# Layer 1's scan: y of head pairs interleaved, exponentials reordered, the last column in its own buffer, sums prepared two steps ahead

## The chip, the core and the metric

The kernel runs on one core of one Trainium2 chip, as one launch. The core has TensorE (PE in the profile, with its weight loads shown apart as PEld), VectorE (DVE), ScalarE (ACT), GpSimd (POOL) and SyncE (SP), each with a queue of its own, tied together by semaphores. The metric is the device time of one execution in microseconds (us), the median over runs. "Span" is the time from the first to the last instruction of the one execution that was profiled.

## The reference, cut to what matters

Eight sublayers follow each other, each with a residual or a projection and a layer norm, over x of 4 batches, 1024 tokens and 128 channels. The change is in the second part of layer 1's first sublayer, a state-space block. Its reference, for one token sequence:

```python
h = jax.nn.silu(conv)                       # 256 channels = 4 heads x 64
dt = jax.nn.softplus(dt_raw + dt_bias)      # one per token and head
A = -jnp.exp(A_log)
A_bar = jnp.exp(A[None, None, :] * dt)
Bu = Bh[:, :, :, None, :] * (dt[..., None, None] * xh[..., None])
# states[t] = A_bar[t] * states[t-1] + Bu[t], per head a 64 x 64 state
_, states = jax.lax.associative_scan(_binary_op, (A_bar[..., None, None], Bu), axis=1)
y = jnp.einsum('bthpn,bthn->bthp', states, Ch).reshape(b, T, D_INNER)
y = y * jax.nn.silu(gate)
y = y @ w_out
return residual + y
```

## The kernel before, in words

All work is in 32-bit floats here. The recurrence is computed in chunks of 128 tokens (P). There are 8 chunks (`NC_`) and 4 batches (`B`), so 32 steps; step n is chunk `ck` of batch `j`, n = 4 ck + j, with the batch running fastest. The first and the last chunk are written out, and the six between run in a hardware loop (`over_chunks`). Layer 1's scan is one block: it starts when the projections are done and ends before the layer norm, with no other work beside it.

A step n does this. The names are the tile names of the profile, with the prefix l1s.

- `stage` (GpSimd): four copies of the chunk's inputs into `acol`, `hs`, `bs`, `ts`, which have one slot per batch.
- `prepare` (TensorE): running sums of the log decay, `run` (four matmuls, each 128x128) and its column form `mid` (`col`), two transposes of h (`htok`), and `gram` = B·C. `run` and `mid` have two slots, q = j % 2. It signals `sums`.
- VectorE: four subtractions make `gap` = run − col, then a copy and a subtraction make `wgap`; this signals `gaps`.
- `finish` of step n − 2 (VectorE): multiply the state by the chunk's total decay (the last column of `into`), multiply y by the gate into `ys`, add TensorE's `delta` to the state; this signals `gated`.
- VectorE: `gm` = gram · mask, `hd` = h · dt.
- ScalarE: three exponentials, `decay` (128x512) of `gap`, `wcol` (128x4) of `wgap`, `into` (64x512) of `run`; each signals `raised`.
- VectorE: `hw` = hd · wcol, then `mix` = decay · gm (128x512), which signals `mixed`. GpSimd meanwhile: `cs` = into · C (64x512), which signals `pool_mixed`.
- TensorE: y. For each of 4 heads one matmul `mix`·`hd` (contraction over 128 rows) starts a 64-row part of `res` and one matmul `cs`·`state` (contraction over 64 rows) completes it; heads 0 and 2 land in output rows 0 to 63, heads 1 and 3 in rows 64 to 127. Then `delta` (`hw`·`ts`, 256 columns), which signals `y_ready`.
- `project` of step n − 1 (TensorE, `fin`), and `add` of step n − 3 (VectorE, into `x_tok`).

The order on each engine is the order of the code: TensorE does prepare(n+1), y(n), project(n−1). VectorE does gap(n), finish(n−2), gm, hd, hw, mix(n), add(n−3). GpSimd does stage(n+1), cs(n). ScalarE's three exponentials of step n wait for `gaps` of n, for `gated` up to n − 2 (the finish that stands in the same step) and for y(n−2). GpSimd's cs(n) and VectorE's hw(n) both wait until `raised` counts all three exponentials of step n, of which `into` is the last.

Of the kernel before, what the change touches and what calls it, by code (L numbers as in the profile page):

```python
# [16 lines left out]
P = 128  # L17
# [962 lines left out]
def layer1_attn(nc, keep, a):  # L980
# [8 lines left out]
    with ExitStack() as st:  # L989
# [171 lines left out]
        with ExitStack() as st2:  # L1161
# [20 lines left out]
            staged, sums, gaps = c2.sem("staged"), c2.sem("sums"), c2.sem("gaps")  # L1182
            raised, mixed, pool_mixed = c2.sem("raised"), c2.sem("mixed"), c2.sem("pool_mixed")
            y_ready, gated, out_ready, added = c2.sem("y_ready"), c2.sem("gated"), c2.sem("out_ready"), c2.sem("added")
            hd_sem, state_sem, zeroed = c2.sem("hd_sem"), c2.sem("state_sem"), c2.sem("zeroed")
            NS = 4

# [11 lines left out]
            with nc.Block() as block:  # L1199

                @block.gpsimd
                def _(pool):
                    def stage(ck, j):
                        pool.wait_ge(y_ready, ck * B + (j + 1))
                        at = ck * P + j * S
                        nc.gpsimd.tensor_copy(acol[:, j], adt[:].rearrange("p t h -> p (t h)")[:, ds(ck * H + j * NC_ * H, H)]).then_inc(staged, 1)
                        nc.gpsimd.tensor_copy(hs[:, j], hT[:, :, ds(at, P)]).then_inc(staged, 1)
                        nc.gpsimd.tensor_copy(bs[:, j], bT[:, ds(at, P)]).then_inc(staged, 1)
                        nc.gpsimd.tensor_copy(ts[:, j], tok[:].rearrange("p t m -> p (t m)")[:, ds(ck * TM + (j * NC_ * TM + H), DS)]).then_inc(staged, 1)

                    def chunk(ck, first, last):
                        for j in range(B):
                            if not (last and j == B - 1):
                                stage(ck if j < B - 1 else ck + 1, (j + 1) % B)

                            pool.wait_ge(raised, (ck * B + j) * 3 + 3)
                            pool.wait_ge(y_ready, ck * B + (j + 3))
                            nc.gpsimd.tensor_tensor(cs[:, j % 2], into[:, j % 2],
                                                    cT[:, ds(ck * P + j * S, P)].unsqueeze(1).to_broadcast([DS, H, P]),
                                                    ALU.mult).then_inc(pool_mixed, 1)  # L1220

                    stage(0, 0)
                    over_chunks(pool, chunk)

                @block.tensor
                def _(pe):
                    pe.sem_inc(y_ready, B)
                    pe.sem_inc(mixed, 2)
                    pe.sem_inc(added, 2)
                    pe.sem_inc(gated, 2)  # L1230
                    pe.wait_ge(zeroed, 1)

                    def project(ck, j):
                        pe.wait_ge(gated, ck * B + (j + 3))
                        pe.wait_ge(added, ck * B + (j + 1))
                        for f in range(F2):
                            ins = nc.tensor.matmul(fin[:, j % 2, 0:D], ys[:, j % 2, f], w_out[:, f], start=(f == 0), stop=(f == F2 - 1))
                        ins.then_inc(out_ready, 1)

                    def prepare(ck, j):  # L1240

                        q = j % 2
                        pe.wait_ge(staged, (ck * B + j) * NS + NS)
                        pe.wait_ge(mixed, ck * B + (j + 1))
                        for h in range(H):
                            nc.tensor.matmul(run[:, q, h], acol[:, j, h:h + 1].to_broadcast([P, P]), keep.upto[:], start=True, stop=True)
                        nc.tensor.matmul(col(q), keep.upto[:], acol[:, j], start=True, stop=True)
                        for f in range(F2):
                            nc.tensor.transpose(htok(q)[:, f * P:(f + 1) * P], hs[:, j, f], keep.ident[:])
                        nc.tensor.matmul(gram(q), bs[:, j], cT[:, ds(ck * P + j * S, P)], start=True, stop=True).then_inc(sums, 1)  # L1250

                    def chunk(ck, first, last):
                        for j in range(B):
                            q = j % 2
                            if not (last and j == B - 1):
                                prepare(ck if j < B - 1 else ck + 1, (j + 1) % B)
                            pe.wait_ge(mixed, ck * B + (j + 3))
                            pe.wait_ge(pool_mixed, ck * B + (j + 1))
                            pe.wait_ge(gated, ck * B + (j + 1))
                            for h in range(H):  # L1260
                                f, o = divmod(h * HD, P)
                                out = yT(q, f)[o:o + HD]
                                nc.tensor.matmul(out, hd[:, q, h * HD:(h + 1) * HD], mix[:, q, h], start=True, stop=False)
                                nc.tensor.matmul(out, state[:, j, h * HD:(h + 1) * HD], cs[:, q, h], start=False, stop=True)
                            nc.tensor.matmul(delta(q), ts[:, j], hw[:, q], start=True, stop=True).then_inc(y_ready, 1)
                            if not (first and j == 0):
                                project(*back(ck, j, 1))

                    prepare(0, 0)
                    over_chunks(pe, chunk)  # L1270
                    project(NC_ - 1, B - 1)

                @block.scalar
                def _(act):
                    def chunk(ck, first, last):
                        for j in range(B):
                            q = j % 2
                            act.wait_ge(gaps, ck * B + (j + 1))
                            act.wait_ge(gated, ck * B + (j + 1))
                            act.wait_ge(y_ready, ck * B + (j + 3))  # L1280
                            nc.scalar.activation(decay[:, q], gap[:, q], ACT.Exp).then_inc(raised, 1)
                            nc.scalar.activation(wcol[:, q], wgap[:, q], ACT.Exp).then_inc(raised, 1)
                            nc.scalar.activation(into[:, q], run[0:DS, q], ACT.Exp).then_inc(raised, 1)

                    over_chunks(act, chunk)

# [1 line left out]
                def _(dve):  # L1288
                    nc.vector.memset(state[:], 0.0).then_inc(zeroed, 1)

                    def finish(ck, j):

                        q = j % 2
                        dve.wait_ge(y_ready, ck * B + (j + 1 + B))
                        last = into[:, q, :, P - 1:P].to_broadcast([DS, H, HD])
                        st_ = state[:, j].rearrange("n (h p) -> n h p", h=H)
                        nc.vector.tensor_tensor(st_, st_, last, ALU.mult).then_inc(state_sem, 1)
                        nc.vector.tensor_tensor(ys[:, q], res[:, q, 0:DI].rearrange("p (f t) -> p f t", f=F2),
# [10 lines left out]
                    def chunk(ck, first, last):  # L1309
                        for j in range(B):  # L1310
# [7 lines left out]
                            if not (first and j < 2):  # L1318
# [2 lines left out]
                            d = dt[:].rearrange("p t h -> p (t h)")[:, ds(ck * H + j * NC_ * H, H)]  # L1321
                            nc.vector.tensor_tensor(hd[:, q].rearrange("p (h d) -> p h d", h=H), htok(q).rearrange("p (h d) -> p h d", h=H),
                                                    d.unsqueeze(2).to_broadcast([P, H, HD]), ALU.mult).then_inc(hd_sem, 1)
                            dve.wait_ge(raised, (ck * B + j) * 3 + 3)
                            dve.wait_ge(hd_sem, (ck * B + j) * 2 + 2)
                            nc.vector.tensor_tensor(hw[:, q].rearrange("p (h d) -> p h d", h=H), hd[:, q].rearrange("p (h d) -> p h d", h=H),
                                                    wcol[:, q].unsqueeze(2).to_broadcast([P, H, HD]), ALU.mult)
# [1895 lines left out]
```

## Time and profile before

| | |
|---|---|
| median of 3 runs | 2873.64 us (2871.42 to 2875.64) |
| the profiled execution's own time | 2874.93 us |
| its span | 2873.2 us |
| busy over the whole span | PE 2270.8 us (79%), DVE 1835.1 (64%), ACT 1342.9 (47%), POOL 562.4 (20%) |
| the scan, from its first copy to its last add | about 1254 to 1463.5 us |
| its matmuls `l1s_res<-l1s_mix` | 128, first at 1263.5, last at 1458.2 us |

The shares of the whole span mix eight sublayers with different limits. What the scan is limited by has to be read inside its 210 us, and since the 32 steps are alike, from one step. In the rows below a timeline row is: start us, duration us, engine, line, operation, output <- inputs, shape, count of merged instructions, and in brackets how long the engine had been idle and what released it. A 32-bit matmul appears as two records. "issue" as releaser is time in which the engine waited for nothing that the profile shows.

### The profile page before, as it was taken

Reading aid. Unit: us, or ns where it says so; the run is one execution under the profiler, and the core shown is the slowest. Engines: PE = TensorE matmul, PEld = TensorE weight load, DVE = VectorE, ACT = ScalarE, POOL = GpSimd, SP = SyncE. Lnnn points to the kernel's source line nnn. Section 1 sums busy time; section 2 is a strip of 40 time slices with the busy share of each in tenths; the row PEclk is TensorE's granted clock in tenths of the full one; section 3 lists DMA queues with packets and bytes.
Section 4 is the critical chain, followed back from the end, with each engine's and each line's share of the span. In section 5 each row is a group of like instructions: output and inputs, shape, how many; then the busy total and the mean of one; then the engine's idle time right before and its main releaser. Section 6 shows DMA issues by size and latency. Waiting matters only on the chain. (4 is left out here: it accounts for less than half of the span.)

```text
span 2873.2 us, 62458 instructions
## 1 busy us (share of the span) xinstructions
PE 2270.8 (79%) x20701; PEld 1281.0 (45%) x20702; DVE 1835.1 (64%) x3507; ACT 1342.9 (47%) x2442; POOL 562.4 (20%) x820
## 2 busy tenths in 40 slices
PE   3599999999976997659957759999994898643352
PEld 2133333333344775336635545555552465322242
DVE  4799999999974334278852677777776333575602
ACT  2388888888842333532213237777773132201021
POOL 2222222222210000024410002222221400320074
PEclk9699999999997998869969889999997999875576
DMA  2211111111110000000014000000004111003024
GB/s 70 82 34 34 34 33 34 33 33 34 32 53 30 0 0 0 7 1 0 0 59 157 1 13 20 18 18 18 18 18 123 39 38 36 25 5 88 3 41 78
DMA packets 98648, 97.61 MB, mean 34 GB/s; under 512 B 15520, under 2 KB 72332, under 8 KB 98316
## 3 DMA queue, kind: packets, MB, share of 16 engines
q1 hardware_dynamic: 90892, 88.13, 10.5%
q0 software_dynamic: 7680, 8.53, 1.7%
q8 instruction: 40, 0.66, 0.1%
q14 instruction: 36, 0.29, 0.0%
HBM read 63.71 MB, written 24.53 MB: 31 GB/s over the span
## 5 line engine op out<-in xcount | busy, mean ns | idle before, releaser
L873 DVE TENSOR_REDUCE l0h_negmax<-l0h_s 128x1 f32<-128x1024 f32 x528 | 633.6, 1222 | 53.1 <-PE l0h_s L790 25.7
L860 ACT ACTIVATE l0h_pT<-l0h_s 128x512 f32<-128x512 f32 x1024 | 556.0, 595 | 166.9 <-PE l0h_s L798 166.8
L2137 DVE TENSOR_REDUCE l2a_negmax<-l2a_sc 128x1 f32<-128x1024 f32 x256 | 310.1, 1216 | 136.5 <-PE l2a_sc L2039 136.5
L2117 ACT ACTIVATE l2a_pT<-l2a_sc,l2a_negmax 128x1024 f32<-128x1024 f32 x256 | 285.7, 1116 | 112.9 <-DVE l2a_negmax L2137 112.8
L798 PE MATMUL l0h_s<-l0h_qs,l0h_ks 112*32 112x512 bf16 x4096 | 336.2, 389 | 0.0
L809 PE MATMUL l0h_mix<-l0h_pT,l0h_vs 128*32 128x256 f32 x4096 | 312.2, 381 | 0.0
L2039 PE MATMUL l2a_sc<-l2a_qT,l2a_kT 64*128 64x512 f32 x512 | 256.2, 619 | 1.3 <-ACT l2a_qT L2103 1.3
L2039 PE MATMUL l2a_sc<-l2a_qT,l2a_kX 64*128 64x512 f32 x512 | 254.4, 619 | 0.0
L790 PE MATMUL l0h_s<-l0h_ks,l0h_qs 32*128 32x512 bf16 x1056 | 208.7, 393 | 25.3 <-DMA l0h_qs<-l_query_parts 18.1
L752 POOL TENSOR_TENSOR l0h_qs<-l0h_diag,l0h_mcut 16x1024 bf16<-16x1024 bf16 x65 | 138.4, 2129 | 293.8 <-DVE l0h_mcut L883 293.8
L798 PEld LDWEIGHTS l0h_s<-l0h_qs,l0h_ks 112*32 112x32 bf16 x4096 | 99.2, 93 | 180.5 <-ACT l0h_pT L860 106.2
L436 DVE SCALAR_TENSOR_TENSOR x_tok<-l0fex_res,l0f_comb,x_tok 128x128 f32 x256 | 72.1, 345 | 157.8 <-PE l0fex_res L385 157.8
L2003 POOL TENSOR_TENSOR l2a_vs<-l2a_xv,l2a_share 128x128 f32<-128x128 f32 x256 | 102.1, 399 | 359.3 <-DVE l2a_share L2150 359.3
L790 PEld LDWEIGHTS l0h_s<-l0h_ks,l0h_qs 32*128 32x128 bf16 x1056 | 49.7, 91 | 245.9 <-issue 209.7
L2051 PEld LDWEIGHTS l2a_out<-l2a_pT,l2a_vs 128*32 128x32 f32 x4096 | 103.9, 109 | 97.3 <-issue 69.0
L414 ACT ACTIVATE l0fex_hid<-l0fex_raw 128x512 f32<-128x512 f32 x128 | 76.4, 597 | 148.6 <-PE l0fex_raw L374 148.6
L2051 PE MATMUL l2a_out<-l2a_pT,l2a_vs 128*32 128x128 f32 x4096 | 138.6, 276 | 1.0 <-POOL l2a_vs L2003 1.0
L385 PEld LDWEIGHTS l0fex_res<-l0f_w,l0fex_hid 128*128 128x128 f32 x1024 | 123.1, 192 | 26.9 <-issue 26.9
L809 PEld LDWEIGHTS l0h_mix<-l0h_pT,l0h_vs 128*32 128x32 f32 x4096 | 124.4, 110 | 23.9 <-issue 0.7
L374 PE MATMUL l0fex_raw<-x_T,l0f_w 128*128 x256 | 122.1, 605 | 14.7 <-PEq L361 14.7
L385 PE MATMUL l0fex_res<-l0f_w,l0fex_hid 128*128 128x128 f32 x1024 | 123.4, 275 | 0.0
L2039 PEld LDWEIGHTS l2a_sc<-l2a_qT,l2a_kX 64*128 64x128 f32 x512 | 85.9, 186 | 60.9 <-issue 37.0
(669 smaller groups left out, 3602.7 us busy)
## 6 DMA issues: line engine op xcount, KB each, us to landing
l0h_qs<-l_query_parts SPq DMA_DIRECT2D x402, 32.0 KB
l2a_kX<-l2a_kT SPq DMA_DIRECT2D x64, 128.0 KB, 2.3
l0h_ks<-l_key_parts SPq DMA_DIRECT2D x268, 16.0 KB
l0h_ks<-l_key_parts SPq DMA_DIRECT2D x134, 32.0 KB
l1f_w<-in_L_ffn_e_W SPq DMA_DIRECT2D x1, 4096.0 KB
l1f_wg<-in_L_ffn_e_Wg SPq DMA_DIRECT2D x1, 4096.0 KB
l_query_parts<-l0p_parts SPq DMA_DIRECT2D x8, 384.0 KB, 2.5
l_key_parts<-l0p_parts SPq DMA_DIRECT2D x8, 384.0 KB, 2.4
```

The lines of the kernel that those rows point to most:

```text
L374: ins = nc.tensor.matmul(raw[0:rows[f], place], up(u, f), x, start=True, stop=True)
L385: ins = nc.tensor.matmul(result(u % 2, j), hid[0:w.shape[0], u % 2, f, j * P:(j + 1) * P], w, start=(f == 0), stop=(f == nf - 1))
L752: nc.gpsimd.tensor_tensor(qs[M:FULL, r].rearrange("p (t q) -> p t q", q=P), diag[M:FULL], mcut[M:FULL].unsqueeze(1).to_broadcast([FULL - M ...
L790: ins = nc.tensor.matmul(s1[:, t % 2, o * GW:(o + 1) * GW], qs[group, r, t * P:(t + 1) * P], ks[group, r, o * GW:(o + 1) * GW], start=True ...
L798: ins = nc.tensor.matmul(s2[k * V1:(k + 1) * V1, o], ks[0:FULL, r, t * P + k * V1:t * P + (k + 1) * V1], qs[0:FULL, r, o * GW:(o + 1) * GW ...
L809: ins = nc.tensor.matmul(mix[k * V1:(k + 1) * V1, q, 0:QB], vs[:, q, t], pT[:, t % TR, k * QB:(k + 1) * QB], start=(t == 0), stop=(t == QT ...
L860: nc.scalar.activation(pT[:, t % TR, o * GW:(o + 1) * GW], s2[:, o], ACT.Exp, scale=INV).then_inc(exp_done, 1)
L873: nc.vector.tensor_reduce(negmax[:, q, 0, t:t + 1], s1[:, t % 2], AX.X, ALU.max, negate=True).then_inc(max_done, 1)
L2039: ins = nc.tensor.matmul(sc[:, slot, half * GW:(half + 1) * GW], keys, qT[rows, r], start=True, stop=True)
L2051: ins = nc.tensor.matmul(out[g * VP:(g + 1) * VP, half * P:(half + 1) * P], vs[:, i, j], pT[:, i, j * P:(j + 1) * P], start=(kt == 0 and h ...
L2117: nc.scalar.activation(pT[:, kt % RING], sc[:, slot], ACT.Exp, bias=negmax[:, slot:slot + 1], accum_out=total[:, kt % RING:kt % RING + 1]) ...
L2137: nc.vector.tensor_reduce(negmax[:, slot:slot + 1], sc[:, slot], AX.X, ALU.max, negate=True).then_inc(max_done, 1)
```

## The change

It has four parts.

1. TensorE, y: the two heads that share an output tile (`f`) go together, first both `mix`·`hd` matmuls, then both `cs`·`state` matmuls.
2. TensorE and GpSimd: `prepare` and `stage` run two steps ahead and not one, and prepare(n+2) stands behind y(n), ahead of project(n−1).
3. ScalarE: the exponentials of a step come as `into`, `at_end`, `decay`, `wcol`; `into` signals `entered`, for which cs(n) waits, and hw(n) waits for `decay` and `wcol`. The wait for `gated` is one step looser.
4. `at_end`, a new exponential of the last column of `run` (64x4), goes to a buffer with a slot per batch, which `finish` reads in place of the last column of `into`.

```diff
@@ GpSimd
-                            if not (last and j == B - 1):
-                                stage(ck if j < B - 1 else ck + 1, (j + 1) % B)
-
-                            pool.wait_ge(raised, (ck * B + j) * 3 + 3)
+                            if not (last and j >= B - 2):
+                                stage(ck if j < B - 2 else ck + 1, (j + 2) % B)
+
+                            pool.wait_ge(entered, ck * B + (j + 1))
...
-                    stage(0, 0)
+                    for j in range(2):
+                        stage(0, j)
@@ TensorE
-                            if not (last and j == B - 1):
-                                prepare(ck if j < B - 1 else ck + 1, (j + 1) % B)
...
-                            for h in range(H):
-                                f, o = divmod(h * HD, P)
-                                out = yT(q, f)[o:o + HD]
-                                nc.tensor.matmul(out, hd[:, q, h * HD:(h + 1) * HD], mix[:, q, h], start=True, stop=False)
-                                nc.tensor.matmul(out, state[:, j, h * HD:(h + 1) * HD], cs[:, q, h], start=False, stop=True)
+                            for f in range(F2):
+                                pair = [(f * (P // HD) + o, yT(q, f)[o * HD:(o + 1) * HD]) for o in range(P // HD)]
+                                for h, out in pair:
+                                    nc.tensor.matmul(out, hd[:, q, h * HD:(h + 1) * HD], mix[:, q, h], start=True, stop=False)
+                                for h, out in pair:
+                                    nc.tensor.matmul(out, state[:, j, h * HD:(h + 1) * HD], cs[:, q, h], start=False, stop=True)
                             nc.tensor.matmul(delta(q), ts[:, j], hw[:, q], start=True, stop=True).then_inc(y_ready, 1)
+                            if not (last and j >= B - 2):
+                                prepare(ck if j < B - 2 else ck + 1, (j + 2) % B)
                             if not (first and j == 0):
                                 project(*back(ck, j, 1))
@@ ScalarE
                             act.wait_ge(gaps, ck * B + (j + 1))
-                            act.wait_ge(gated, ck * B + (j + 1))
                             act.wait_ge(y_ready, ck * B + (j + 3))
+                            if not (first and j == 0):
+                                act.wait_ge(gated, ck * B + j)
+                            nc.scalar.activation(into[:, q], run[0:DS, q], ACT.Exp).then_inc(entered, 1)
+                            nc.scalar.activation(at_end[:, j], run[0:DS, q, :, P - 1], ACT.Exp).then_inc(ended, 1)
                             nc.scalar.activation(decay[:, q], gap[:, q], ACT.Exp).then_inc(raised, 1)
                             nc.scalar.activation(wcol[:, q], wgap[:, q], ACT.Exp).then_inc(raised, 1)
-                            nc.scalar.activation(into[:, q], run[0:DS, q], ACT.Exp).then_inc(raised, 1)
@@ VectorE
                         dve.wait_ge(y_ready, ck * B + (j + 1 + B))
-                        last = into[:, q, :, P - 1:P].to_broadcast([DS, H, HD])
+                        dve.wait_ge(ended, ck * B + (j + 1))
+                        last = at_end[:, j].unsqueeze(2).to_broadcast([DS, H, HD])
...
-                            dve.wait_ge(raised, (ck * B + j) * 3 + 3)
+                            dve.wait_ge(raised, (ck * B + j) * 2 + 2)
```

How the change moves instructions is seen best in two places. First TensorE, in the written-out first chunk. Before, from the last two matmuls of y(0) over prepare(2) to the first heads of y(1):

```order
L1263 MATMUL l1s_res<-l1s_mix,l1s_hd 64x128
L1264 MATMUL l1s_res<-l1s_cs,l1s_state 64x128
L1265 MATMUL l1s_res<-l1s_hw,l1s_ts 64x256
L1246 MATMUL l1s_run<-upto,l1s_acol 128x128 x4
L1247 MATMUL l1s_mid<-l1s_acol,upto 128x4
L1249 MATMUL l1s_mid<-ident,l1s_hs 128x128 x2
L1250 MATMUL l1s_mid<-l1a_cT,l1s_bs 128x128
L1263 MATMUL l1s_res<-l1s_mix,l1s_hd 64x128
L1264 MATMUL l1s_res<-l1s_cs,l1s_state 64x128
L1263 MATMUL l1s_res<-l1s_mix,l1s_hd 64x128
L1264 MATMUL l1s_res<-l1s_cs,l1s_state 64x128
```

After, the whole of y(1), then prepare(3), project(0) and the start of y(2):

```order
L1264 MATMUL l1s_res<-l1s_mix,l1s_hd 64x128 x2
L1266 MATMUL l1s_res<-l1s_cs,l1s_state 64x128 x2
L1264 MATMUL l1s_res<-l1s_mix,l1s_hd 64x128 x2
L1266 MATMUL l1s_res<-l1s_cs,l1s_state 64x128 x2
L1267 MATMUL l1s_res<-l1s_hw,l1s_ts 64x256
L1249 MATMUL l1s_run<-upto,l1s_acol 128x128 x4
L1250 MATMUL l1s_mid<-l1s_acol,upto 128x4
L1252 MATMUL l1s_mid<-ident,l1s_hs 128x128 x2
L1253 MATMUL l1s_mid<-l1a_cT,l1s_bs 128x128
L1240 MATMUL l1s_fin<-l1a_w_out,l1s_ys 128x128 x2
L1264 MATMUL l1s_res<-l1s_mix,l1s_hd 64x128 x2
```

Of the matmuls of one y, eight rows that alternate in the tile shape have become four rows of two; the sums (`run`, `mid`) now stand between y and the projection, and the projection (`fin`) stands directly ahead of the next y. Before, it stood directly behind y, ahead of the sums.

Second ScalarE, the start of its first chunk. Before:

```order
L1281 ACT_TABLE_LOAD
L1281 ACTIVATE l1s_decay<-l1s_gap 128x512
L1282 ACTIVATE l1s_wcol<-l1s_wgap 128x4
L1283 ACTIVATE l1s_into<-l1s_run 64x512
L1281 ACTIVATE l1s_decay<-l1s_gap 128x512
```

After:

```order
L1287 ACT_TABLE_LOAD
L1287 ACTIVATE l1s_into<-l1s_run 64x512
L1288 ACTIVATE l1s_at_end<-l1s_run 64x4
L1289 ACTIVATE l1s_decay<-l1s_gap 128x512
L1290 ACTIVATE l1s_wcol<-l1s_wgap 128x4
L1287 ACTIVATE l1s_into<-l1s_run 64x512
```

`into`, on which GpSimd's `cs` depends, has moved from the end of a step's exponentials to their head, and one small exponential has come in behind it.

## Rows read from the trace of the kernel before

**Rows 1.** Windows view, a stretch in mid-scan: each engine's busy time, PEclk last.
```profile
core 0: us, PE busy (x) PEld busy (x) DVE busy (x) ACT busy (x) POOL busy (x), PEclk, DMA share, GB/s
1300.00:1400.00 100.00, 95.92 (x593) 61.91 (x594) 83.67 (x226) 19.51 (x49) 45.75 (x82) 1.00 0.00 0
```

**Rows 2.** Waits, 1290 to 1450 us: who waited for whom, total us, times, longest.
```profile
ACT l1s_decay L1281 <- DVE l1s_state L1301: 127.5, 26, 4.9
POOL l1s_cs L1218 <- ACT l1s_into L1283: 86.6, 26, 3.4
DVE l1s_hw L1326 <- ACT l1s_into L1283: 24.6, 26, 1.0
PEld l1s_res L1263 <- DVE l1s_mix L1328: 11.5, 27, 0.5
```

**Rows 3.** Timeline, one step in mid-scan on DVE, ACT and POOL.
```profile
1335.82 0.63 ACT L1281 ACTIVATE l1s_decay<-l1s_gap 128x512 f32<-128x512 f32 x1 [4.95 <-DVE l1s_state L1301]
...
1336.45 0.57 ACT L1283 ACTIVATE l1s_into<-l1s_run 64x512 f32<-64x512 f32 x1
...
1337.15 0.43 DVE L1326 TENSOR_TENSOR l1s_hw<-l1s_hd,l1s_wcol 128x256 f32<-128x256 f32 x1 [0.97 <-ACT l1s_into L1283]
...
1337.28 1.42 POOL L1218 TENSOR_TENSOR l1s_cs<-l1s_into,l1a_cT 64x512 f32<-64x512 f32 x1 [3.39 <-ACT l1s_into L1283]
1337.49 1.76 DVE L1328 TENSOR_TENSOR l1s_mix<-l1s_decay,l1s_gm 128x512 f32<-128x512 f32 x1
...
1338.65 0.64 POOL L1206 COPY l1s_acol<-l1a_adt 128x4 f32 x1
1339.17 0.28 DVE L1306 SCALAR_TENSOR_TENSOR x_tok<-x_tok,l1s_fin 128x128 f32 x1
...
1339.37 1.13 DVE L1314 TENSOR_SCALAR l1s_gap<-l1s_run,l1s_mid 128x128 f32<-128x128 f32 x4
...
1340.61 0.16 DVE L1317 TENSOR_TENSOR l1s_wgap<-l1s_run,l1s_wcol 128x4 f32<-128x4 f32 x1
...
1341.91 0.41 DVE L1322 TENSOR_TENSOR l1s_hd<-l1s_mid,l1a_dt 128x256 f32<-128x256 f32 x1
1341.95 0.63 ACT L1281 ACTIVATE l1s_decay<-l1s_gap 128x512 f32<-128x512 f32 x1 [4.92 <-DVE l1s_state L1301]
```

**Rows 4.** Timeline, TensorE in that step: y, delta, project, prepare, next y.
```profile
1339.31 0.43 PE L1263 MATMUL l1s_res<-l1s_mix,l1s_hd 128*64 128x128 f32 x2 [0.28 <-DVE l1s_mix L1328]
...
1342.19 0.65 PE L1265 MATMUL l1s_res<-l1s_hw,l1s_ts 128*64 128x256 f32 x2
...
1342.77 0.71 PE L1237 MATMUL l1s_fin<-l1a_w_out,l1s_ys 128*128 128x128 f32 x4
...
1343.32 1.06 PE L1246 MATMUL l1s_run<-upto,l1s_acol 128*128 128x128 f32 x8
...
1344.21 0.28 PE L1247 MATMUL l1s_mid<-l1s_acol,upto 128*128 128x4 f32 x2
...
1344.70 0.48 PE L1250 MATMUL l1s_mid<-l1a_cT,l1s_bs 64*128 x2
...
1345.43 0.43 PE L1263 MATMUL l1s_res<-l1s_mix,l1s_hd 128*64 128x128 f32 x2 [0.25 <-DVE l1s_mix L1328]
```

**Rows 5.** Timeline in layer 2: sixteen 32-column matmuls, then the next tile shape.
```profile
1901.69 1.08 PE L2051 MATMUL l2a_out<-l2a_pT,l2a_vs 128*32 128x128 f32 x32
...
1902.70 0.44 PE L2060 MATMUL l2a_side<-ident,l2a_outT 128*128 128x128 f32 x2
```

**Rows 6.** Groups view: count | busy us, mean ns. VectorE alone, 512 columns.
```profile
L1921 DVE TENSOR_TENSOR l1h_v_tok<-l1vpt_acc,l1vpt_bias 128x512 f32<-128x512 f32 x8 | 5.5, 692 | 11.2 <-PE l1vpt_acc L1908 11.2
```

**Rows 7.** Timeline, TensorE: y(0)'s first two matmuls, and the first of y(2), y(31).
```profile
1263.54 0.69 PE L1263 MATMUL l1s_res<-l1s_mix,l1s_hd 128*64 128x128 f32 x2 [1.53 <-DVE l1s_mix L1328]
...
1264.16 0.69 PE L1264 MATMUL l1s_res<-l1s_cs,l1s_state 64*64 64x128 f32 x2
...
1278.23 0.43 PE L1263 MATMUL l1s_res<-l1s_mix,l1s_hd 128*64 128x128 f32 x2
...
1454.97 0.43 PE L1263 MATMUL l1s_res<-l1s_mix,l1s_hd 128*64 128x128 f32 x2 [1.74 <-DVE l1s_mix L1328]
```

More of the change, by code:

```diff
@@ L1184, in layer1_attn @@
             y_ready, gated, out_ready, added = c2.sem("y_ready"), c2.sem("gated"), c2.sem("out_ready"), c2.sem("added")
+            at_end = c2.sb("at_end", [DS, B, H])
+            entered, ended = c2.sem("entered"), c2.sem("ended")
             hd_sem, state_sem, zeroed = c2.sem("hd_sem"), c2.sem("state_sem"), c2.sem("zeroed")
@@ L1259, in chunk @@
                             pe.wait_ge(gated, ck * B + (j + 1))
-                            for h in range(H):
-                                f, o = divmod(h * HD, P)
-                                out = yT(q, f)[o:o + HD]
-                                nc.tensor.matmul(out, hd[:, q, h * HD:(h + 1) * HD], mix[:, q, h], start=True, stop=False)
-                                nc.tensor.matmul(out, state[:, j, h * HD:(h + 1) * HD], cs[:, q, h], start=False, stop=True)
+                            for f in range(F2):
[4 more added lines that the diff above has]
+                                    nc.tensor.matmul(out, state[:, j, h * HD:(h + 1) * HD], cs[:, q, h], start=False, stop=True)
                             nc.tensor.matmul(delta(q), ts[:, j], hw[:, q], start=True, stop=True).then_inc(y_ready, 1)
+                            if not (last and j >= B - 2):
+                                prepare(ck if j < B - 2 else ck + 1, (j + 2) % B)
                             if not (first and j == 0):
                                 project(*back(ck, j, 1))
-                    prepare(0, 0)
+                    for j in range(2):
+                        prepare(0, j)
                     over_chunks(pe, chunk)
```

## The prediction

> **What bounds the kernel now.** The scan stands alone in its 210 us, so the whole-span shares say little. I read first the windows view of a stretch in mid-scan [rows 1]: TensorE is shown busy 95.9 of 100 us and VectorE 83.7, at a granted clock of 1.00 (2.4 GHz). Neither is idle, and a change that frees only one of them stops at the other. Second, the waits [rows 2]: ScalarE waits long for `l1s_state`, the last operation of finish, 127.5 us in 26 steps; GpSimd's cs waits for `into`; VectorE waits 24.6 us, 0.95 a step, for `into` before hw; TensorE's loads wait 11.5 us in all for mix. Third, one step in order of time [rows 3, 4], where the ring can be followed: finish ends, ScalarE runs decay, wcol and into in 1.2 us, VectorE idles 0.97 us until into is done and then does hw, mix, add, gap, wgap and finish again. From decay to decay is 6.13 us, and that ring of VectorE and ScalarE sets the step. TensorE is right behind: its step has only 0.25 us of waiting. From y(2) at 1278.23 to y(31) at 1454.97 are 29 steps [rows 7], 6.09 each.
>
> **The hidden wait in mix.** mix takes 1.76 us. Another two-input operation of 512 columns on VectorE takes 0.69 [rows 6]. In rows 3, cs runs 1337.28 to 1338.70, and mix ends at 1339.25, 0.55 after it; the 4-column copy to `acol`, issued at 1338.65, ends at 1339.29, when mix has ended. cs itself ends 1.12 after the end of hw (1337.58). That reads as operations that take turns: cs behind hw, mix behind cs, the copy behind mix. The Trainium skill says the same in "SBUF — State Buffer", "Who interferes with whom": GpSimd and a VectorE operation with two inputs in SBUF hold a shared pair of ports exclusively for a whole instruction. If that is so, mix is worth 0.69 wherever cs is out of its way, and the price of 1.76 is not its own.
>
> **TensorE, step by step** [rows 4]. y is 8 matmuls from 1339.31 to 1342.19, 0.36 each. The four `run` matmuls, with the same 128 columns but no change of shape, take 1343.32 to 1344.21, 0.22 each; so 0.14 of each of y's is the change between the 128*64 and 64*64 shapes. delta takes 0.58 to the next start, project 0.55, run 0.89, the rest of prepare up to gram 0.49, gram to the next y 0.73 less the 0.25 wait, 0.48. Sum 5.87. After the change the matmuls of a pair have the same shape and different output halves, so there are 4 changes of shape and not 8. What the second of a pair costs no row of this scan shows. From above it is 0.22, a matmul without a change of shape. From below it is nothing: in layer 2, 16 matmuls of 128 columns over four output quarters take 1.01 us including one change [rows 5], so 0.87 / 16 = 0.05 each; four side by side cost what one costs. I take nothing, since those rows are the same thing with narrower tiles, and a negative cost has no cause. Saved: 4 x 0.36 = 1.44. Added: gram (64*128) is now followed by project (128*128), one more change, 0.14. New TensorE step: 5.87 - 1.44 + 0.14 = 4.57.
>
> The Trainium skill has a rule against this: "TensorE: Matmul & The Clock Gate", "Part 3: Packing small matmuls — row/col tiling", says a weight load overlaps a running matmul only if its row group differs. Here both of a pair use the same rows. Rows 5 speak against it, as their matmuls all use 128 rows and still overlap; it is the first rival below.
>
> **VectorE and ScalarE, step by step** [rows 3]. Set the end of mix(n-1), 1339.25, to 0. gap starts at 0.12, wgap ends at 1.52, hd starts at 2.66 and ends at 3.07. ScalarE no longer waits for finish(n-2), which now reads at_end; its looser wait, for finish(n-3), is met a step earlier. It starts after `gaps`, 0.15 on (handovers here take 0.13 to 0.26): into 1.67 to 2.24, at_end, decay, then wcol ends near 3.03 (decay to wcol to into are 0.54 and 0.09 apart, so 0.57 + 0.09 + 0.54 + 0.19 in all). at_end is a 64x4 exponential that no row shows; it lies between wcol's 0.09 step and into's 0.57, and even the upper end lands before the next limit, so I cost it at nothing. So hw could start at 3.12 and the 0.97 us of idling go. But cs now starts at 2.24 + 0.26 = 2.50, while VectorE is in finish and gm, gram and y coming from PSUM, and runs until 3.62 (1.12) or 3.92 (1.42, if its shown length is its own). hw waits for it, ends about 0.28 after it (half of mix's 0.55), and mix, at its own price, ends 0.64 later: 4.54 to 4.84. The acol copy, now queued behind cs, may slip in between hw and mix, some 0.1. New VectorE step: 4.5 to 4.9. Without any clash it would be 3.12 + 0.34 + 0.69 = 4.15.
>
> **What the other edits cost.** Sums two steps ahead: same instructions, moved. prepare(n+2) needs mix(n), which y(n) ahead of it already waited for. It ends about 1.44 + 0.58 + 1.9 = 3.9 after the start of y(n), and gap(n+2) wants it a step and more after that start, so it has about a microsecond of cover; with the old place, only one step ahead, a 4.6 us ring would not have had it. project(n-1) is later by prepare, 1.9 us; it waits for finish(n-1), 2.5 us after mix(n), and comes at 3.9, and add(n-1) wants it two steps on, so nothing. stage(n+2) waits for y(n-2), done long before; POOL's work is 45.75 of 100 us [rows 1] in 16.3 steps, 2.8 a step, some of that waiting, and fits in 4.6. The two more waits on semaphores are for things long done.
>
> **Sum.** The two rings, 4.57 and 4.5 to 4.9, are two steps apart in buffers, so the slower rules and their waits don't add. I take 4.6. 29 steps x (6.09 - 4.6) = 43.2. The first two y: y(0) runs at the low clock, 0.62 from matmul to matmul [rows 7], so 4 x 0.62 = 2.5, and y(1) 1.4: 3.9. The last y, 1.4 to 2.5: 2. Together 49.1. The profiled execution's own time is 2874.93, 1.3 over the median; 2874.93 - 49.1 = 2825.8, and against the median 2824.5. I say 2825. With 4.45 to 4.9 for the step it is 2820 to 2834.
>
> **Rivals.**
> - The halves don't overlap. Then a pair's second matmul costs 0.22: TensorE's step is 4.57 + 0.88 = 5.45, 29 x 0.64 = 18.6, with 1.5 for the first two y and 0.8 for the last 21: 2853. For it: no 64-column pair stands in the trace. Against: rows 5. By the Trainium skill's rule on row groups (same page and section as above) it would be this one.
> - mix keeps its price. If 1.76 is its own, the VectorE step loses only the idling: 6.13 - 0.92 = 5.2; 29 x 0.89 = 25.8, with 3.9 and 2 for the ends 32: 2842. For it: mix was never seen without cs beside it. Against: rows 6, and the fixed 0.55 after cs.
> - The other side: the clock falls. A ring on VectorE or GpSimd leaves TensorE waiting, with y now taking half the time, and TensorE drops to its low level. Its step would be 4.57 x 0.62 / 0.36 = 7.9, and 29 x 1.8 = 52, less 6 for the ends: 2920. It decides from about half the steps at the low clock (4.6 + 3.3 s = 6.09, s = 0.45). For it: y(0) at 0.62 after 1.53 us of waiting, and y(31) after 1.74 [rows 7]. Against: the step of before has only 0.25 of waiting at 1.00, and I expect no more than 0.3 after.
> - The change doesn't reach the ring: some wait that I read as met holds the exponentials where they were, and TensorE's gain becomes waiting for mix. Then within 0.2% of 2874. Against: each wait was followed above and has a step of room.
>
> **How the numbers follow.** Forecast 0.70, no overlap 0.14, mix at its price 0.10, low clock 0.03, no change 0.03. The range 2816 to 2855 takes in the forecast's own 2820 to 2834, with room below for a ring without clashes at 4.4, and both middle rivals; it leaves out some 0.12. About 0.2% (6 us) is what a measurement of this kernel can tell from no change. Faster: 0.70 + 0.14 + 0.10 = 0.94; same 0.03; slower 0.03.
>
> **What would show it.** Right: the step 4.5 to 4.7 between decays; the two mix·hd matmuls of a pair starting within 0.1 and y spanning 1.5 before delta; mix shown near 0.7 to 0.9 with cs ending before it starts, and hw long instead, near 0.8; decay following wgap by some 0.7; TensorE's waits for mix and VectorE's waits for sums both small; PEclk 1.00. Wrong: delta 2.3 behind y's start (no overlap); mix still 1.7; a new wait of gap for `mid`, or of y for cs; PEclk under 1 in mid-scan.

## The result, and the profile after

The changed kernel takes 2834.64 us (median of 4 runs, 2832.26 to 2835.54) against 2874.64 (4 runs on the same chip, 2871.42 to 2877.05). The ratio is 0.986, 95% interval 0.9843 to 0.9877: 40 us faster. Forecast were 2825, with a range of 2816 to 2855. The gain is there and its main mechanism is as forecast, but by the profiles about 8 us of it are missing (49.1 us forecast, 41.1 measured in the scan), and much of this text is about them.

The profiled execution took 2832.26 us, span 2830.5 (before: 2874.93 and 2873.2). The scan, taken from the first copy to `acol` to the first statistics of the layer norm behind it, runs from 1255.18 to 1423.98, 168.8 us, where it ran from 1253.95 to 1463.82, 209.9. That is 41.1 of the 42.7 us between the two profiled executions. TensorE's clock over the whole span is much the same, 0.889 after and 0.892 before, so the clock is no reason for the gain. In the scan it turns out to be the reason for what is missing.

First the windows view of the kernel after: busy time and count of each engine, then the granted clock (PEclk) and DMA.

```profile
core 0: us, PE busy (x) PEld busy (x) DVE busy (x) ACT busy (x) POOL busy (x), PEclk, DMA share, GB/s
1265.00:1270.00 5.00, 5.00 (x25) 3.25 (x24) 2.40 (x7) 1.26 (x4) 2.49 (x5) 0.50 0.00 0
...
1280.00:1285.00 5.00, 5.00 (x25) 3.25 (x25) 2.62 (x8) 0.97 (x4) 2.21 (x5) 0.50 0.02 5
...
1290.00:1300.00 10.00, 10.00 (x70) 7.01 (x68) 6.97 (x24) 1.26 (x4) 3.78 (x10) 0.85 0.00 0
1300.00:1400.00 100.00, 99.75 (x782) 67.55 (x779) 96.58 (x301) 27.76 (x88) 60.96 (x108) 1.00 0.00 0
```

The last row answers to [rows 1]. In the same 100 us TensorE now starts 782 matmuls instead of 593, at a clock of 1.00, and VectorE is busy 96.58 us instead of 83.67. Both are full (VectorE's share holds waiting that is shown inside `hw`, see below), so this step has two limits of nearly one length. The rows above it are the surprise. From 1265 to 1285 TensorE is busy without a gap and yet is granted 0.50 (1.2 GHz); only in 1290 to 1300 does it rise: the mean of 0.85 over these 10 us puts the rise at about 1293. Before, the same view shows it up some 22 us sooner, at about 1271:

```profile
1265.00:1270.00 5.00, 5.00 (x16) 2.26 (x16) 2.42 (x3) 1.04 (x3) 2.84 (x5) 0.50 0.00 0
1270.00:1275.00 5.00, 5.00 (x30) 3.48 (x29) 2.61 (x11) 0.16 (x1) 0.00 (x0) 0.87 0.00 0
```

The waits of the kernel after, 1290 to 1400 (total us, times, longest), answer to [rows 2]:

```profile
ACT l1s_into L1287 <- DVE l1s_wgap L1325: 80.3, 23, 6.3
POOL l1s_cs L1220 <- ACT l1s_into L1287: 35.9, 17, 4.7
...
DVE l1s_gap L1322 <- PE l1s_mid L1253: 2.8, 1, 2.8
```

ScalarE no longer waits for `l1s_state`, the end of finish, but for `wgap`, and VectorE no longer appears waiting for `into` (24.6 us before). VectorE's only wait for TensorE is a single one of 2.8, in the first, slow steps.

Then one step in mid-scan of the kernel after, on the timeline (start, duration, engine, line, operation, idle time before it in brackets). It answers to [rows 3, 4].

```profile
1331.15 0.44 PE L1264 MATMUL l1s_res<-l1s_mix,l1s_hd 128*64 128x128 f32 x4
1331.52 0.44 PE L1266 MATMUL l1s_res<-l1s_cs,l1s_state 64*64 64x128 f32 x4
...
1332.19 0.16 DVE L1325 TENSOR_TENSOR l1s_wgap<-l1s_run,l1s_wcol 128x4 f32<-128x4 f32 x1
...
1332.52 0.59 ACT L1287 ACTIVATE l1s_into<-l1s_run 64x512 f32<-64x512 f32 x1 [3.33 <-DVE l1s_wgap L1325]
1332.62 0.65 PE L1267 MATMUL l1s_res<-l1s_hw,l1s_ts 128*64 128x256 f32 x2
...
1333.02 0.15 ACT L1288 ACTIVATE l1s_at_end<-l1s_run 64x4 f32<-64x4 f32 x1
...
1333.29 1.26 POOL L1220 TENSOR_TENSOR l1s_cs<-l1s_into,l1a_cT 64x512 f32<-64x512 f32 x1 [1.78 <-ACT l1s_into L1287]
...
1334.10 0.74 DVE L1334 TENSOR_TENSOR l1s_hw<-l1s_hd,l1s_wcol 128x256 f32<-128x256 f32 x1
1334.50 0.38 POOL L1208 COPY l1s_acol<-l1a_adt 128x4 f32 x1
...
1334.76 0.68 DVE L1336 TENSOR_TENSOR l1s_mix<-l1s_decay,l1s_gm 128x512 f32<-128x512 f32 x1
...
1335.09 0.71 PE L1240 MATMUL l1s_fin<-l1a_w_out,l1s_ys 128*128 128x128 f32 x4
...
1335.73 0.44 PE L1264 MATMUL l1s_res<-l1s_mix,l1s_hd 128*64 128x128 f32 x4
```

Four readings. y to y is 1335.73 - 1331.15 = 4.58. y itself, from its start to delta's at 1332.62, is 1.47, where 8 matmuls took 2.88: a pair of two costs 0.37, where one alone cost 0.36 before. `cs` now ends at 1334.55, before `mix` starts, and `mix` takes 0.68 where it took 1.76. And the wait has moved into `hw`: issued at 1334.10, it ends at 1334.84, 0.29 behind `cs`; it takes 0.74 here, and from 0.42 to 0.92 in other steps.

Last, the starts of TensorE's first y's, and of the last, in the kernel after [rows 7]:

```profile
1271.14 0.69 PE L1264 MATMUL l1s_res<-l1s_mix,l1s_hd 128*64 128x128 f32 x4
...
1279.30 0.70 PE L1264 MATMUL l1s_res<-l1s_mix,l1s_hd 128*64 128x128 f32 x4
...
1287.47 0.70 PE L1264 MATMUL l1s_res<-l1s_mix,l1s_hd 128*64 128x128 f32 x4
...
1294.48 0.44 PE L1264 MATMUL l1s_res<-l1s_mix,l1s_hd 128*64 128x128 f32 x4
...
1299.07 0.44 PE L1264 MATMUL l1s_res<-l1s_mix,l1s_hd 128*64 128x128 f32 x4
...
1417.99 0.44 PE L1264 MATMUL l1s_res<-l1s_mix,l1s_hd 128*64 128x128 f32 x4 [1.11 <-DVE l1s_mix L1336]
```

These are y(1) to y(5) and y(31). The steps from y(1), y(2) and y(3) are 8.2, 8.2 and 7.0 long, with no gap on TensorE; the clock rises within the third. The step from y(4) is at the high clock again, 4.59. From y(5) on, 26 steps take 1417.99 - 1299.07 = 118.92, 4.57 each on average. The last of them has no sums to prepare and takes 3.87; the other 25 take 4.60 each, most of them 4.58.

Behind y(31), delta, in the kernel before and then in the kernel after:

```profile
1459.41 1.11 PE L1265 MATMUL l1s_res<-l1s_hw,l1s_ts 128*64 128x256 f32 x2
```

```profile
1419.57 1.11 PE L1267 MATMUL l1s_res<-l1s_hw,l1s_ts 128*64 128x256 f32 x2
```

From the start of y(31) to delta are 1459.41 - 1454.97 = 4.44 before and 1419.57 - 1417.99 = 1.58 after. Before, the clock fell within this last y: behind its first two matmuls the others started 0.62 apart.

### The profile page after: what moved, and what is told of

Read it like the earlier page. It is cut to its first block and busy times, and to the rows that moved or that the text cites. A ratio compares the mean times of both kernels' runs of the same rounds, so it can differ in the third digit from the quotient of the medians.

```text
span 2830.5 us, 62516 instructions
## 1 busy us (share of the span) xinstructions
PE 2234.1 (79%) x20701; PEld 1268.2 (45%) x20702; DVE 1811.6 (64%) x3507; ACT 1344.3 (47%) x2474; POOL 560.5 (20%) x820
```

## The experiments

All kernels are variants of the two. Each is compared with the kernel before, run on the same chip in the same batch. The scan's numbers are those of its one profiled execution. The step is the mean of the 25 from y(5) to y(30); before it is 6.11.

| kernel | median us (runs) | ratio, 95% interval | scan, us | step, us | clock up at about |
|---|---|---|---|---|---|
| changed kernel | 2834.6 (4) | 0.986, 0.9843 to 0.9877 | 168.8 | 4.60 | 1293 |
| the same again | 2836.5 (4) | 0.987, 0.9853 to 0.9886 | 166.2 | 4.61 | 1288 |
| pairs alone | 2883.4 (6) | 1.0036, 1.0023 to 1.0048 | 219.7 | 6.57 (6.1 to 7.8) | 1280, falls again |
| pairs alone, filled | 2874.3 (10) | 1.000, 0.9991 to 1.001 | 207.4 | 6.11 | 1277 |
| all but the pairs | 2868.0 (10) | 0.9984, 0.9974 to 0.9994 | 202.4 | 6.00 | 1271 |
| exponentials alone | 2863.6 (6) | 0.996, 0.9948 to 0.9973 | 197.1 | 5.81 | 1271 |
| all but two steps ahead | 2844.4 (4) | 0.9899, 0.9882 to 0.9915 | 178.0 | 5.06 | 1286 |
| changed, warmed ahead | 2824.4 (4) | 0.9825, 0.9809 to 0.9842 | 153.8 | 4.61 | high from the start |
| y in fours | 2822.1 (4) | 0.9813, 0.9796 to 0.9831 | 156.8 | 4.61 | 1268 |
| fours, project earlier | 2823.5 (4) | 0.9828, 0.9812 to 0.9845 | 158.8 | 4.61 | 1270 |
| that, add earlier | 2819.0 (4) | 0.9802, 0.9778 to 0.9825 | 152.5 | 4.45 | 1268 |
| that, warmed ahead | 2821.7 (4) | 0.981, 0.9791 to 0.983 | 150.6 | 4.45 | high from the start |

The changed kernel was run once more beside these, to have a second profile of it.

> The changed kernel once more, unedited, for a second profile: the time near 2834. If the late rise of TensorE's clock in the scan (steps 0 to 3 at the low level) belongs to this order of work, it comes again within a few us of 1290; if it is chance, it comes elsewhere and the profiled time differs by up to 8 us.

It gave the same time and the same slow start: the clock rose at about 1288 in this execution.

**Pairs alone.** The kernel before, with only y changed:

```diff
-for h in range(H):
-    nc.tensor.matmul(out, hd.., mix[:, q, h], start=True, stop=False)
-    nc.tensor.matmul(out, state.., cs[:, q, h], start=False, stop=True)
+for f in range(F2):
+    for h, out in pair:
+        nc.tensor.matmul(out, hd.., mix[:, q, h], start=True, stop=False)
+    for h, out in pair:
+        nc.tensor.matmul(out, state.., cs[:, q, h], start=False, stop=True)
```

> The kernel before with part 1 alone (y of head pairs interleaved). Theory A, the ring of VectorE and ScalarE sets the step of before: y shrinks to 1.5 us, TensorE waits some 1.6 us a step for mix, the step stays 6.1 and the time stays within 4 us of before. Theory B, TensorE sets the step: 29 x 1.44 = 41 us less. On the clock: if the interleaved pairs are what delays the rise to the high level (in the changed kernel it came at 1290 us, before at 1271), it comes late here too, or is even lost in mid-scan; if the late rise is chance or has to do with the order of the work, it comes near 1271.

It is 10 us slower than before. Its windows and four starts of y:

```profile
1300.00:1400.00 100.00, 85.80 (x550) 58.64 (x549) 78.81 (x215) 19.02 (x48) 41.53 (x75) 0.81 0.00 0
```

```profile
1330.34 0.69 PE L1263 MATMUL l1s_res<-l1s_mix,l1s_hd 128*64 128x128 f32 x4
...
1338.08 0.44 PE L1263 MATMUL l1s_res<-l1s_mix,l1s_hd 128*64 128x128 f32 x4
...
1344.29 0.44 PE L1263 MATMUL l1s_res<-l1s_mix,l1s_hd 128*64 128x128 f32 x4 [1.04 <-DVE l1s_mix L1329]
...
1350.42 0.44 PE L1263 MATMUL l1s_res<-l1s_mix,l1s_hd 128*64 128x128 f32 x4 [1.11 <-DVE l1s_mix L1329]
```

The old ring of VectorE and ScalarE sets 6.13 to 6.2 us, TensorE waits over 1 us a step for `mix` (and another 0.42 to 0.55 ahead of `project`), and the granted clock falls to 0.50 for a step at a time, mean 0.81. A step at the low clock is 1338.08 - 1330.34 = 7.74, longer than the ring. This is the third rival of the prediction, with nearly its price of 7.9, in a kernel in which only TensorE was made shorter. In the changed kernel it does not occur in mid-scan (granted 1.00): there the ring became shorter too, and TensorE is busy 99.75 of 100 us.

**The same, filled.** One 512-column matmul a step, whose result nobody reads, stands ahead of TensorE's wait for `mix`. It writes to y's own buffer, so the wait for `gated` comes ahead of it:

```diff
+pe.wait_ge(gated, ck * B + (j + 1))
+nc.tensor.matmul(res[:, q], keep.ident[:], keep.ones[:], start=True, stop=True)
 pe.wait_ge(mixed, ck * B + (j + 3))
 pe.wait_ge(pool_mixed, ck * B + (j + 1))
-pe.wait_ge(gated, ck * B + (j + 1))
```

> The kernel with part 1 alone, plus one matmul of 512 columns per step whose result nothing reads, in TensorE's idle time ahead of y. Theory: part 1 alone was slower (2883) because TensorE, waiting about 1 us of each step for mix, was granted 0.77 to 0.83 of its clock in mid-scan. Filled, the clock stays at 1.00, the step is the ring's 6.1 and the time falls to 2870 to 2874, 10 us under part 1 alone, by adding work. Rival: the pairs themselves cost the time, then 2883 or more.

```profile
1300.00:1400.00 100.00, 91.30 (x619) 54.66 (x618) 83.40 (x229) 20.26 (x51) 44.33 (x80) 1.00 0.00 0
```

The clock stays at 1.00 in mid-scan and the time is back at that of before: the ratio is 1.000 instead of 1.0036, so more work on TensorE takes 8 us off (9.9 us over the kernel before without it, 1.7 with it, each in its own batch). So the loss of the pairs alone is the clock, and without that loss they are worth nothing by themselves: the step is 6.11, as before, and TensorE did not set it.

**All but the pairs**, and **the exponentials with the last column's buffer alone**. The first is the changed kernel with y head by head; the second also has the sums one step ahead, as before:

```diff
+if not (last and j == B - 1):
+    prepare(ck if j < B - 1 else ck + 1, (j + 1) % B)
 pe.wait_ge(mixed, ck * B + (j + 3))
 ... y, delta
-if not (last and j >= B - 2):
-    prepare(ck if j < B - 2 else ck + 1, (j + 2) % B)
```

> The changed kernel with part 1 undone (y head by head again, the rest as changed). Theory A and the sum of the prediction: TensorE's step is 5.87 + 0.14 = 6.0, VectorE's ring 4.5, so the step is 6.0 and the time 29 x 0.1 = 3 us below before, 2871; y spans 2.9 us, mix takes 0.68. Rival, that the ring of VectorE alone held before and TensorE has slack: a step near 5.2 or less, 2850 or less. Clock: rise near 1271 if the pairs are its cause, near 1290 if the two-steps-ahead order is.

> The kernel before with parts 3 and 4 alone (exponentials reordered, looser wait, last column in its own buffer; sums one step ahead, y head by head). mix falls to 0.68 and hw rises to 0.74, the ring of VectorE could run at 4.5, but TensorE's step of 5.87 takes over: 29 x 0.22 = 6 us less, 2868. Rival: the ring of VectorE and ScalarE was all that held the step and TensorE's sum is too high: a step of 5.2 or less, 2848 or less.

Two starts of y in each, first all but the pairs, then the exponentials alone:

```profile
1331.50 0.43 PE L1264 MATMUL l1s_res<-l1s_mix,l1s_hd 128*64 128x128 f32 x2
...
1337.50 0.43 PE L1264 MATMUL l1s_res<-l1s_mix,l1s_hd 128*64 128x128 f32 x2
```

```profile
1330.11 0.43 PE L1265 MATMUL l1s_res<-l1s_mix,l1s_hd 128*64 128x128 f32 x2
...
1334.10 0.68 DVE L1333 TENSOR_TENSOR l1s_mix<-l1s_decay,l1s_gm 128x512 f32<-128x512 f32 x1
...
1335.92 0.43 PE L1265 MATMUL l1s_res<-l1s_mix,l1s_hd 128*64 128x128 f32 x2
```

The steps are 6.00 and 5.81, where the prediction's sum over TensorE gives 6.0 with gram ahead of project and 5.87 without; TensorE is busy 100.00 of the 100 us from 1300 in both. `mix` is 0.68 with y still head by head, so its shorter time comes from the order of the exponentials and not from the pairs. Without the pairs the place two steps ahead costs 4.4 us (2868.0 against 2863.6; each against the kernel before, the intervals do not overlap).

**All but two steps ahead.** The changed kernel with the prepare of the last diff, and its stage likewise:

> The changed kernel with part 2 undone (sums and stage one step ahead, prepare ahead of y as before; pairs and exponentials as changed). Theory of the prediction: the sums come just when gap wants them (4.45 us after mix, wanted at 4.6), so TensorE waits for mix and VectorE for sums in turn; step 4.6 to 4.9, 2835 to 2844, and with TensorE waiting the clock may dip. Rival: part 2 is worth nothing or costs its one change of shape, step 4.45 to 4.5 and 2832 or less.

```profile
1331.65 0.44 PE L1265 MATMUL l1s_res<-l1s_mix,l1s_hd 128*64 128x128 f32 x4
1331.76 1.14 DVE L1320 TENSOR_SCALAR l1s_gap<-l1s_run,l1s_mid 128x128 f32<-128x128 f32 x4 [0.43 <-PE l1s_mid L1252]
...
1334.40 0.71 PE L1239 MATMUL l1s_fin<-l1a_w_out,l1s_ys 128*128 128x128 f32 x4 [0.64 <-DVE l1s_state L1307]
...
1336.74 0.44 PE L1265 MATMUL l1s_res<-l1s_mix,l1s_hd 128*64 128x128 f32 x4
```

The step shown is 5.09 and the mean 5.06, longer than the 4.6 to 4.9 expected. VectorE waits 0.43 for the sums, and TensorE 0.64 for finish before it can project, as project now stands ahead of prepare. I had left out this second one; I read the two as feeding each other, which no run shows apart. It is 28 us faster than the kernel before, the changed kernel 37 and 40 in its two batches. With the pairs, then, two steps ahead gain some 9 to 12 us, where without them they cost 4.4.

**Warmed ahead.** Back to the missing 8 us. If the low clock at the start is their cause, TensorE made busy before the first y should bring them back. 9 matmuls of 512 columns, unread, go into the block before the scan (TensorE's only ones there), and 3 ahead of y(0):

```diff
+pe.wait_ge(conv_ready, 6)
+for k in range(9):
+    nc.tensor.matmul(spin[:, k % 2], keep.ident[:], keep.ones[:], start=True, stop=True)
 ...
 for j in range(2):
     prepare(0, j)
+for k in range(3):
+    nc.tensor.matmul(fin[:, k % 2], keep.ident[:], keep.ones[:], start=True, stop=True)
```

> The changed kernel with matmuls that nothing reads, nine of 512 columns in the block before the scan (TensorE is idle there) and three between the first sums and y(0). Theory: the changed kernel fell short of 4.6 x 29 because its steps 0 to 3 ran at the low clock, 7.0 to 8.2 us each; at the high level from the start y(4) comes some 13 us earlier: 2822. Rival: the clock falls back after the first sums since the pairs keep it low, and the time stays at 2835 or rises.

```profile
1265.00:1270.00 5.00, 5.00 (x35) 2.77 (x33) 4.15 (x12) 1.26 (x4) 3.65 (x7) 1.00 0.00 0
```

```profile
1270.06 0.44 PE L1271 MATMUL l1s_res<-l1s_mix,l1s_hd 128*64 128x128 f32 x4
...
1274.65 0.44 PE L1271 MATMUL l1s_res<-l1s_mix,l1s_hd 128*64 128x128 f32 x4
```

These are y(1) and y(2). The clock is 1.00 from the first y, and the steps are 4.59 from y(1) on. The scan is 12 to 15 us shorter than in the two profiles of the changed kernel. It starts 1.5 to 3.3 us later in exchange, as the nine matmuls end only just ahead of it. The whole is 48 us faster than the kernel before, where the changed kernel is 37 and 40: 8 to 11 us back.

That this lands at 2824.4, beside the forecast's 2825, is in part luck. From y(2) on it is the missing piece: y(2) to y(31) takes 1407.36 - 1274.65 = 132.71, 6.0 less than in the changed kernel. But the scan's start up to y(2) falls to 16.14, 8.1 less than before where 3.9 had been forecast, since here y(0) and the sums ahead of it run at the high clock too; the later start of the scan (4.6 behind the kernel before) takes that back.

**y in fours.** All four `mix`·`hd` first, then all four `cs`·`state`. `start` is set for heads 0 and 1 alone, the first on their output rows. Part of the diff, with `out(h)` for the output of head h:

```diff
+for h in range(H):
+    nc.tensor.matmul(out(h), hd.., mix[:, q, h], start=(f == 0), stop=False, skip_group_check=True)
+for h in range(H):
+    nc.tensor.matmul(out(h), state.., cs[:, q, h], start=False, stop=True, skip_group_check=True)
```

> The changed kernel with all four mix·hd matmuls of y first and then all four cs·state (project where the change put it). TensorE's step would be 4.59 - 0.28 = 4.31, VectorE's ring was seen at 4.60 in the run with the earlier projection, so the step stays 4.6 with 0.3 of waiting. Theory C: the arrangement of y decides when the clock rises; with four it rises near 1270 again and the time is 2823 to 2826. Theory D: that early rise was chance or belongs to the moved projection; then 2832 to 2836.

```profile
1265.00:1270.00 5.00, 5.00 (x32) 3.45 (x30) 2.30 (x6) 0.98 (x4) 2.75 (x5) 0.66 0.00 0
1270.00:1275.00 5.00, 4.93 (x45) 3.55 (x46) 4.83 (x19) 1.26 (x4) 2.82 (x5) 1.00 0.00 0
...
1300.00:1400.00 100.00, 94.48 (x784) 68.27 (x783) 96.45 (x305) 27.24 (x87) 59.25 (x107) 1.00 0.00 0
```

In mid-scan nothing is gained: the step is 4.61 on average, TensorE is busy 94.48 us of 100 and now waits for VectorE. Yet the medians are 12 us apart (2834.6 and 2822.1; each against the kernel before on its own chip, 40 and 54), and the scan is 12.0 us shorter than in the changed kernel's first profile, 9.4 than in its second. With equal steps in mid-scan this gain is the start: the clock is up at about 1268 instead of 1293.

**Fours, with project earlier**, and then **with add earlier too**. In the first, project stands between the transposes and gram, which saves a change of shape. In the second, VectorE's `add` moves from behind `mix` to ahead of the wait of `hw`, where VectorE stands idle anyway:

```diff
+if not (first and j < 3):
+    add(*back(ck, j, 3))
 dve.wait_ge(raised, (ck * B + j) * 2 + 2)
 ... hw, mix
-if not (first and j < 3):
-    add(*back(ck, j, 3))
```

> The changed kernel with fewer changes of tile shape: all four mix·hd matmuls of y first, then all four cs·state, and project between the transposes and gram. Three changes of 0.14 less: TensorE's step 4.59 - 0.42 = 4.17, below VectorE's ring of 4.37 (seen in the last steps), so the step is 4.4: 27 x 0.2 = 5 us less, 2830. Rival: TensorE now waits 0.2 us a step, the clock drops or rises later still, and it is no faster or slower than 2835.

> The run with fours and the earlier projection, plus add(n-3) on VectorE moved from behind mix to ahead of hw, where VectorE waits for cs. Theory: VectorE's ring is what holds the step at 4.60, and 0.5 of it is hw standing behind cs; the 0.20 of add fits into that, so the step is 4.40 and the time 29 x 0.2 = 6 us less, 2818. Rival: something else holds 4.60 (cs behind y_ready, TensorE), then 2823 as without it.

The first missed: a step of 4.4 was expected and it stayed at 4.61, as VectorE sets it. That its time of 2823.5 is still below the 2830 expected comes from the early clock, which had not been expected. TensorE waits 0.2 to 0.67 a step for `mix`, mostly 0.50:

```profile
1330.19 0.66 PE L1264 MATMUL l1s_res<-l1s_mix,l1s_hd 128*64 128x128 f32 x8 [0.50 <-DVE l1s_mix L1340]
...
1334.85 0.66 PE L1264 MATMUL l1s_res<-l1s_mix,l1s_hd 128*64 128x128 f32 x8 [0.50 <-DVE l1s_mix L1340]
```

The second shortens VectorE's ring itself:

```profile
1334.55 0.27 DVE L1318 SCALAR_TENSOR_TENSOR x_tok<-x_tok,l1s_fin 128x128 f32 x1
...
1335.38 0.68 DVE L1342 TENSOR_TENSOR l1s_mix<-l1s_decay,l1s_gm 128x512 f32<-128x512 f32 x1
...
1339.78 0.68 DVE L1342 TENSOR_TENSOR l1s_mix<-l1s_decay,l1s_gm 128x512 f32<-128x512 f32 x1
```

`add` fills time in which `hw` would have waited for `cs` anyway, and the step is 4.40 here, 4.45 on average. 2819.0 us is the shortest time of the study, 57.6 under the kernel before in its batch; against y in fours alone the intervals overlap.

**All together.** The last one with the warming added:

> The run before this one plus the matmuls that nothing reads ahead of the scan and of y(0), so that TensorE's clock is high from step 0. The early steps 0 and 1 at the high level instead of the low: 5 us less than without, 2813. Rival: with the clock rising at 1270 anyway the warming saves only what the sums of steps 0 and 1 take, and the block with them starts the scan 1 to 3 us later; then 2816 to 2820.

2821.7: no gain over the one without it (intervals overlap), though the scan is 1.9 us shorter, and a miss: 2813 was expected, and 2816 to 2820 by the rival. With fours the clock rises early by itself and there is little left to warm; the scan starts 1.5 us later for it.

## Why the prediction was right, and where it was not

- **TensorE's step, 4.57.** Measured 4.58 in most steps and 4.60 on average. That the second of a pair costs nothing held (0.37 a pair), so the first rival, no overlap at 5.45 a step, is refuted. The Trainium skill's rule in "TensorE: Matmul & The Clock Gate", "Part 3: Packing small matmuls — row/col tiling", by which a weight load overlaps a running matmul only where the row groups differ, is not borne out by these pairs: both use the same rows, and loads and matmuls of two take the time of one. The terms 5.87 and 6.0 were measured apart as 5.81 and 6.00; the one more change of shape between them thus cost 0.19, where 0.14 had been taken.
- **VectorE's step, 4.5 to 4.9.** Measured 4.6 where it is seen alone, with y in fours and TensorE waiting. `mix` at 0.68 refutes the second rival, and `hw` ends 0.29 behind `cs`, where 0.28 was forecast. That this is one engine waiting for the other over memory ports is what "SBUF — State Buffer", "Who interferes with whom" of the Trainium skill says; the runs show only the turns, and that the waiting time is counted as duration of the waiting instruction.
- **at_end at nothing.** It takes 0.15 and lies beside VectorE's finish.
- **Two steps ahead.** The claim that the old place would not have had cover at a 4.6 ring held, by more than I had put on it: 5.06.
- **The start, which failed.** Two terms of the sum took the clock for given: "the first two y ... 3.9", and 29 steps that were all to be 4.6. Only y(0) was priced at the low clock, as in the kernel before [rows 7]. In the changed kernel y(0) to y(3) ran at it. Measured from the scan's start to y(2): 24.28 us before, 24.12 after, so 0.2 gained and not 3.9. y(0) itself gave 2.4 of its 2.5 (1264.13 to 1266.62, against 1263.54 to 1268.47); y(1) at the low clock gave 0.4 and not 1.4, and what stands behind it up to y(2) took 2.6 longer. y(2) to y(31): 176.74 before, 138.69 after, so 38.05 and not 43.2. The steps from y(2), y(3) and y(4), two of them slow, took 1299.07 - 1279.30 = 19.77 where three at 4.6 are 13.8: 6.0 lost, less 0.7 for the short last step of 3.87 (the rest is rounding). The end gained 2.9 where 2 was forecast, all of it in y(31): 1.58 where 4.44 before. In all 0.2 + 38.05 + 2.9 = 41.1 of 49.1. Warming, which leaves the order of the scan as it is, took the same stretch from y(2) to y(31) to 132.71, 44.0 less than before, and brought back 8 to 11 us in all; that the low clock at the start held back the missing gain is shown by this.
- **The third rival** had the right mechanism, and a slow step of 7.9 where 7.7 (pairs alone) and 8.2 (the changed kernel) were measured. It was in the wrong place: I asked whether waiting in mid-scan would bring the clock down, and not whether it would come up at the start as before. Its sign of the end, y(31) after a wait of 1.74, is real in the kernel before, though the one row shown for it (0.43) is still at the high clock: the fall comes behind it.
- **The parts do not add.** Medians, each less that of the kernel before in its own batch: pairs +10, exponentials -10, both -28, with two steps ahead -37 and -40 (its two batches). The prediction's reading that two rings stood side by side explains it: what shortens one alone gains little.

**What stays open.** Why the clock rises late with pairs. TensorE is busy without a gap from 1264.13 in the changed kernel and stays at the low level until about 1293. In these profiles the rise goes with the arrangement of y: head by head at about 1271 (3 kernels), in pairs at 1280 to 1293 (4 profiles of 3 kernels; with the filling between them 1277), in fours at 1268 to 1270 (3 kernels). From 1265 to 1270 TensorE is shown busy 5.00 of 5 us in the changed kernel and in fours alike. Between pairs and fours only the order of y's matmuls and their `start` differ in the code, but TensorE's waits moved with it, so it is an observation and no rule. That taking away the low clock at the start gains 8 to 11 us is shown, why it stays low is not.

## What to carry to other kernels

When two engines' rings are of nearly one length, price both and shorten both in one change: each alone may gain little, and may even lose, as the pairs alone did (10 us), where TensorE was left waiting and its granted clock fell. Read the granted clock of the first steps of a stage by itself, since a clock read in mid-stage says nothing about when it rose. Look at where a wait is hidden in a duration (`mix` 1.76 for 0.68), and move the instruction that holds it up.

## What the hardware showed unexpectedly

- TensorE, busy without a gap, was granted the low clock for over 25 us (1264.13 to about 1293), and one matmul a step that nobody reads made a kernel 8 us faster (ratio to the kernel before 1.0036 and 1.000), with the clock at 1.00 where it had been 0.81.
- With waits of 1.0 to 1.2 us ahead of y and 0.42 to 0.55 ahead of the projection, in steps of 6.1 to 6.2, the granted clock fell to 0.50 for whole steps (pairs alone, mean 0.81). With waits of 0.2 to 0.67 ahead of y in steps of 4.6 (fours, project earlier) it was not seen to fall.
- Two matmuls with 64-column weights on the same rows, with different output halves, run side by side (0.37 for two, 0.36 for one), as the four 32-column ones of layer 2 do [rows 5]. A change of tile shape costs 0.14 by my estimate from rows 4 (0.36 less 0.22), and 0.19 by the two kernels that differ by one (6.00 and 5.81).
